# A graph network with two normalised residual blocks: order of layer 4's additions, place of layer 2's bias, size of the last unit of work, and places of setup work

### What does this kernel compute?

```python
def gcn_conv(x, src, dst, W, b, n):          # D^-1/2 (A+I) D^-1/2 X W + b
    xw = x @ W
    deg = segment_sum(ones, dst, n) + 1.0
    dinv = rsqrt(deg)
    msg = xw[src] * (dinv[src] * dinv[dst])[:, None]
    return segment_sum(msg, dst, n) + (dinv * dinv)[:, None] * xw + b

def block0(x):                               # three convolutions: "layers" 1 to 3
    h = relu(gcn_conv(x, W1, b1))
    h = relu(gcn_conv(h, W2, b2))
    return gcn_conv(h, W3, b3)

def block1(x):                               # "layer 4"
    h_self, h_neigh = x @ W_self, x @ W_neigh
    h_sparse = top_32_of_each_row(h_neigh)
    neigh = segment_sum(h_sparse[src], dst, n) / maximum(deg_without_loops, 1.0)[:, None]
    return h_self + neigh

x = layernorm(x + block0(x))
x = layernorm(x + block1(x))
```

### What was edited?

Seven parts:

- Layer 4 on VectorE: the results of chunks 0 and 1 are added to the residual tiles (`evacuate`) before either chunk is normalised. Chunks from 2 on are added and normalised unit by unit as before. VectorE's and GpSimd's loops over layer 4 are unrolled.
- Layer 4's chunks 4 and 6 are done in three units, two tiles, one tile and one tile, in place of two pairs (`units`). The last tile has a PSUM bank of its own (`APART`, bank 6).
- Layer 2's bias: six DMA transfers during layer 1 put three rows of root degrees into rows 125 to 127 of `AT`, at tile 0, and three rows of bias into the same rows of `X`. The high-part matmuls of tile 0 in layer 2 contract over 128 rows in place of 125. The two bias matmuls per chunk and VectorE's diagonals for them are gone.
- The first power on GpSimd covers one tile's degrees in place of four; the next covers tiles 2 to 4. VectorE's addition to the second set of degrees moves from before the second tile to before the third.
- `later_tables`: the splitting of `W2` and `W3` and five operations on the tables of reciprocal degrees move on VectorE from before the first chunk of layer 1 to behind its diagonals.
- TensorE's first two waits for a free bank (steps 0 and 4 of the counting loop) are gone.
- SyncE's stores of the output and its waits follow the units.

```diff
--- before.py
+++ after.py
@@ -74,7 +74,9 @@
 XA = 3
 
 SUMS = (((4, 21),), ((1, 4), (21, 24)), ((0, 1), (24, 25)))
-POWERS = ((1, 5), (5, 10), (10, 24))
+POWERS = ((1, 2), (2, 5), (5, 10), (10, 24))
+
+EARLY = 5
 
 FIRST = 3
 
@@ -122,6 +124,18 @@
 
 
 PAIRS = pairs_before(NC)
+
+
+def units(i):
+
+
+    nt = chunk(i)[1]
+    return [*pairs(nt)[:-1], (2, 3), (3, 4)] if i >= 4 and i % 2 == 0 else pairs(nt)
+
+
+def units_before(i):
+
+    return sum(len(units(c)) for c in range(i))
 
 
 def gnn(nc, x, src, dst, w1, b1, w2, b2, w3, b3, wself, wneigh, out):
...
@@ -490,6 +507,13 @@
                         reload(l, range(3))
                     if i == NC - 1:
                         reload(l, range(3, NC - 1))
+                    if l == 0 and i == 1:
+
+                        sp.wait_ge(s_dg, 1)
+                        for c, (sq, bq) in enumerate(((0, 0), (0, 1), (1, 0))):
+                            sp.dma_start(sum_rows[c][:, 0, :].rearrange("o (t n) -> o t n", n=TR),
+                                         sdT16[32 * sq:32 * sq + NT, :]).then_inc(s_bias, 16)
+                            sp.dma_start(X[TR + c:TR + c + 1, 0:D], BR[64 * bq:64 * bq + 1, 1, :]).then_inc(s_bias, 16)
                     if i < NC - 1:
                         sp.wait_ge(s_ph, NT * l + first_of(i) + nt)
                         sp.wait_ge(s_pl, NT * l + first_of(i) + nt)
...
@@ -587,15 +611,15 @@
             last.then_inc(s_pc, 1)
 
             for n, (a, b) in enumerate(POWERS):
-                pool.wait_ge(s_degc, min(n + 1, 2))
+                pool.wait_ge(s_degc, 1 if b <= EARLY else 2)
                 pool.tensor_tensor(dinv[:, a:b], deg[:, a:b], mhalf[:, a:b], ALU.pow).then_inc(s_pow, 1)
...
@@ -636,10 +660,8 @@
                     pool.tensor_tensor(hl[:, 1, :], neigh_row[o % 2], hl[:, 0, :],
                                        ALU.subtract).then_inc(s_pl, 1)
 
-            def layer4(i, k):
-                finish_rstd(chunk(i)[1], PAIRS + pairs_before(i))
-
-            chunks(pool, layer4)
+            for i in range(NC):
+                finish_rstd(units(i), PAIRS + units_before(i))
 
         @block.scalar
         def _(act):
@@ -906,7 +928,7 @@
 
 
             dve.wait_ge(s_dcol, 1)
-            c = POWERS[0][1]
+            c = EARLY
             dve.tensor_scalar(deg[:, 1:c], P[0:TR, DB, 1:c], 1.0, None, ALU.add).then_inc(s_degc, 1)
             dve.wait_ge(s_ident, 1)
             link(dve.tensor_copy(ident16[:, :], ident[:, 0:TR]))
@@ -925,6 +947,8 @@
             dve.wait_ge(s_pow, 1)
             for n, t in enumerate(ORDER):
                 if n == 1:
+                    dve.wait_ge(s_pow, 2)
+                if n == FIRST - 1:
                     dve.wait_ge(s_dcol, 2)
                     dve.tensor_scalar(deg[:, c:NT - 1], P[0:TR, DB + 1, c:NT - 1], 1.0, None,
                                       ALU.add).then_inc(s_degc, 1)
@@ -964,27 +988,9 @@
             link(dve.tensor_copy(BR[:, :, :], B12[:, :, :]))
             link(dve.tensor_tensor(BR[64:128, :, :], B12[64:128, :, :], BR[64:128, :, :], ALU.subtract))
 
...
             dve.tensor_reduce(blocksel[:, :], ident.rearrange("p (q t) -> p t q", q=4)[:, 0:NT, :],
                               axis=mybir.AxisListType.X, op=ALU.add)
 
...
             dve.wait_ge(s_sdt, 1)
             link(dve.tensor_copy(sdT16[:, :], P[:, 4, 0:TR]))
 
@@ -1017,6 +1023,27 @@
                 dve.scalar_tensor_tensor(hT[:, 1, :, 0:n], z, 0.0, hT[:, 0, :, 0:n],
                                          ALU.max, ALU.subtract).then_inc(s_h, 1)
 
+            def later_tables():
+
+                link(dve.tensor_scalar(W2p[:, :, 0, :], W[:, :, D:2 * D], WS, None, ALU.mult))
+                link(dve.scalar_tensor_tensor(W2p[:, :, 1, :], W[:, :, D:2 * D], WS, W2p[:, :, 0, :],
+                                              ALU.mult, ALU.subtract))
+
+                for k in range(HB):
+                    last = dve.tensor_scalar(W3p[k][:, 0, :], W3[:, k, :], WS, None, ALU.mult)
+                link(last)
+                for k in range(HB):
+                    last = dve.scalar_tensor_tensor(W3p[k][:, 1, :], W3[:, k, :], WS, W3p[k][:, 0, :],
+                                                    ALU.mult, ALU.subtract)
+                link(last)
+
+                link(dve.tensor_scalar(rdeg, deg, WS, None, ALU.mult))
+                link(dve.reciprocal(rdeg, rdeg))
+                link(dve.tensor_scalar(rneigh, deg, -1.0, 1.0, ALU.add, ALU.max))
+                link(dve.reciprocal(rneigh, rneigh))
+                link(dve.tensor_scalar(rdeg1, rdeg, 1.0 / WS1, None, ALU.mult))
+                dve.sem_inc(s_rd, 1)
+
             def layer1(i, k):
                 n = chunk(i)[1] * TR
                 b = 2 * (k % 2)
@@ -1024,20 +1051,18 @@
                 dve.tensor_tensor(hT[:, 1, :, 0:n], P[:, b:b + 2, 0:n], hT[:, 0, :, 0:n],
                                   ALU.subtract).then_inc(s_z, 1)
                 diagonals(i)
+                if k == 0:
+
+                    later_tables()
                 dve.wait_ge(s_w1x, i + 1)
                 rectify(i, 4, 0)
                 low_parts(i, k, 0)
 
             def layer2(i, k):
                 li = NC + i
-                if k != 1:
-                    dve.wait_ge(s_used, NC * li)
-                    diagonals(i)
                 dve.wait_ge(s_used, NC * (li + 1))
                 dve.wait_ge(s_wx, li)
                 rectify(i, 2 * ((NC + k) % 2), 1)
-                if k == 0:
-                    diagonals(1)
                 low_parts(i, k, 1)
 
             chunks(dve, layer1)
@@ -1054,10 +1079,19 @@
 
             chunks(dve, layer2)
 
-            def normalise(i, k, before, bank, scale, ready, apart=False):
-
-
-                t0, nt = chunk(i)
+            def evacuate(i, k, bank, scale, ready, h, a, b):
+
+                ready(h)
+                for j in range(a, b):
+                    p, side = (APART, 0) if (a, b) == (3, 4) else (bank + j // 2, j % 2)
+                    last = dve.scalar_tensor_tensor(ring_tile(k, j), P[0:TR, p, side * D:(side + 1) * D],
+                                                    scale[:, bass.ds(chunk(i)[0] + j, 1)], ring_tile(k, j),
+                                                    ALU.mult, ALU.add)
+                last.then_inc(s_aev, 1)
+
+            def normalise(i, k, before, bank, scale, ready, parts, apart=False):
+
+
                 base = done[0]
 
                 def finish(h, a, b):
@@ -1067,14 +1101,9 @@
                         dve.tensor_scalar(ring_tile(k, j), ring_tile(k, j), mv[0:TR, j, 0:1], rstd[0:TR, j:j + 1],
                                           ALU.subtract, ALU.mult).then_inc(s_ln, 1)
 
-                for h, (a, b) in enumerate(pairs(nt)):
-                    ready(h)
-                    for j in range(a, b):
-                        last = dve.scalar_tensor_tensor(ring_tile(k, j),
-                                                        P[0:TR, bank + j // 2, (j % 2) * D:(j % 2 + 1) * D],
-                                                        scale[:, bass.ds(t0 + j, 1)], ring_tile(k, j),
-                                                        ALU.mult, ALU.add)
-                    last.then_inc(s_aev, 1)
+                for h, (a, b) in enumerate(parts):
+                    if ready:
+                        evacuate(i, k, bank, scale, ready, h, a, b)
                     dve.wait_ge(s_aev, before + h + 1)
                     for j in range(a, b):
                         last = dve.bn_stats(stats[0:TR, j, :], ring_tile(k, j))
@@ -1099,7 +1128,8 @@
                     kc = c if k < 2 else k
                     dve.wait_ge(s_used, NC * (2 * NC + c + 1))
                     dve.wait_ge(s_xb, c + 1)
-                    normalise(c, kc, pairs_before(c), 2 * ((2 * NC + kc) % 2), dinv, lambda h: None)
+                    normalise(c, kc, pairs_before(c), 2 * ((2 * NC + kc) % 2), dinv, lambda h: None,
+                              pairs(chunk(c)[1]))
 
                 def base(j):
 
@@ -1158,12 +1188,30 @@
                     if k < 3:
                         dve.wait_ge(s_used, 3 * NC * NC + 4 * (NC - 1) + 1 + k + h * (k == 2))
                     else:
-                        dve.wait_ge(s_used, 3 * NC * NC + 2 * NC * (i - 1) + NC * (h + 1))
-
-                dve.wait_ge(s_xr[k % 2], len(ROWS) * (16 * (4 - k % 2) + 8 * (i + 2 - k % 2)))
-                normalise(i, k, PAIRS + pairs_before(i), 4 if k == 2 else 2 * ((3 * NC + k) % 2), rneigh, ready, k >= 2)
-
-            chunks(dve, layer4)
+                        dve.wait_ge(s_used, 3 * NC * NC + 4 * NC + NC * (units_before(i) - units_before(3) + h + 1))
+
+                def loaded(k):
+
+                    dve.wait_ge(s_xr[k % 2], len(ROWS) * (16 * (4 - k % 2) + 8 * (i + 2 - k % 2)))
+
+                def bank(k):
+
+                    return 4 if k == 2 else 2 * ((3 * NC + k) % 2)
+
+                if k == 0:
+
+                    loaded(0)
```

(61 more changed lines are left out.)

### Where does the old version spend its time?

The page is one execution under the profiler, slowest core; times in us unless marked ns, Lnnn a source line. Parts: engine busy times, 40 slices in busy tenths (PEclk is TensorE's granted clock), DMA queues, the critical chain, the costliest instruction groups (busy, mean ns, idle before and its releaser), DMA issues.

```text
span 849.0 us, 15726 instructions
## 1 busy us (share of the span) xinstructions
PE 795.6 (94%) x5205; PEld 556.9 (66%) x5205; DVE 450.9 (53%) x1441; ACT 220.3 (26%) x326; POOL 73.8 (9%) x133
## 2 busy tenths in 40 slices
PE   8876788889999999999999999999999999989996
PEld 5433444444564555547455547998999998989996
DVE  7999999998622211223122122267766876333222
ACT  4999999734110110101000000011111111000000
POOL 1000000002000000000000000123233222011000
PEclk9999999999999999999999999999999999999999
DMA  9000000001010000130100024112112242122210
GB/s 208 19 2 0 2 1 1 2 10 39 1 31 1 25 24 24 54 97 2 31 24 1 25 78 97 32 30 82 32 50 72 64 127 70 39 77 77 51 46 24
DMA packets 37693, 35.48 MB, mean 42 GB/s; under 512 B 3591, under 2 KB 37560, under 8 KB 37635
## 3 DMA queue, kind: packets, MB, share of 16 engines
q1 hardware_dynamic: 37219, 34.51, 15.7%
q10 hardware_dynamic: 416, 0.20, 0.1%
HBM read 19.77 MB, written 14.46 MB: 40 GB/s over the span
## 4 chain that ended last, share of the span: by engine, by line
PE 68%; DVE 23%; issue 4%; ACT 3%; POOL 1%; DVEq 0%; ACTq 0%; SPq 0%; POOLq 0%
PE P L1319 30%; PE P L1329 27%; DVE SX L888 13%; PE P L1385 4%; DVE lohot L885 4%; PE P L1440 3%; ACT AT L703 2%; PE P L1368 2%; DVE SX L1144 1%; DVE B L1138 1%; DVE SX L1073 1%; PE P L1428 1%; DVE stats L1080 1%; PE P L1242 1%; PE P L1180 1%
## 5 line engine op out<-in xcount | busy, mean ns | idle before, releaser
L1329 PE MATMUL P<-SX,AT 125*125 125x256 f16 x2500 | 276.8, 273 | 2.2 <-DVE SX L1073 2.2
L1329 PEld LDWEIGHTS P<-SX,AT 125*125 (+1 forms) x2500 | 273.6, 137 | 3.8 <-issue 2.4
L1319 PE MATMUL P<-AT,SX 125*128 (+2 forms) x1400 | 269.8, 352 | 0.3 <-DVE SX L940 0.3
L1319 PEld LDWEIGHTS P<-AT,SX 125*128 125x128 f16 x1400 | 127.5, 97 | 135.1 <-DVE SX L940 0.5
L1293 PE MATMUL P<-SX,lohot 128*128 128x500 f16 x548 | 146.5, 393 | 37.8 <-DVE SX L888 21.5
L888 DVE TENSOR_SCALAR SX<-SX 128x500 f16<-128x500 f16 x548 | 148.4, 345 | 1.0 <-PE P L1293 0.9
L1293 PEld LDWEIGHTS P<-SX,lohot 128*128 128x128 f16 x548 | 75.9, 144 | 107.8 <-issue 88.9
L1005 DVE SCALAR_TENSOR_TENSOR SX<-P,tabs,SX 125x256 f16<-125x256 f32 (+1 forms) x50 | 20.9, 478 | 129.3 <-ACT SX L735 129.3
L703 ACT ACTIVATE AT<-P 128x1000 f16<-128x1000 f32 x79 | 78.2, 990 | 30.5 <-PE P L1293 30.4
L735 ACT ACTIVATE SX<-P,tabs 125x256 f16<-125x256 f32 (+1 forms) x50 | 19.8, 475 | 243.5 <-PE P L1385 243.5
L708 ACT ACTIVATE P<-zero 128x1000 f32<-128x1000 f32 x75 | 75.5, 1007 | 6.9
(11 more groups left out here) (164 smaller groups left out, 380.2 us busy)
## 6 DMA issues: line engine op xcount, KB each, us to landing
SX<-xparts SPq DMA_DIRECT2D x15, 448.0 KB
SX<-in_x SPq DMA_DIRECT2D x12, 448.0 KB
xparts<-SX SPq DMA_DIRECT2D x10, 448.0 KB
base<-SX SPq DMA_DIRECT2D x25, 112.0 KB
SX<-base SPq DMA_DIRECT2D x6, 448.0 KB
out<-SX SPq DMA_DIRECT2D x12, 224.0 KB
xparts<-SX SPq DMA_DIRECT2D x23, 112.0 KB
SX<-xparts SPq DMA_DIRECT2D x15, 52.0 KB
```

The source lines that it names most:

```text
L1319: last = pe.matmul(P[:, 2 * (k % 2) + h, 0:nt * TR], lhs, rhs, start=first and u == 0 and a == 0, stop=final and u == n - 1 and a == 1)
L1329: last = pe.matmul(P[0:TR, bank + j // 2, (j % 2) * D:(j % 2 + 1) * D], lhs, rhs, start=first and u == 0 and a == 0 and j % 2 == 0, stop=f ...
```

### What were the times without the change?

| what | value |
|---|---|
| median of 3 runs | 852.62 us (851.47 to 853.06) |
| profiled execution: its own time / span of the core | 851.3 us / 849.0 us |
| TensorE matmul (PE) busy | 795.6 us (94%), 5205 matmuls |
| VectorE (DVE) busy | 450.9 us (53%) |
| ScalarE (ACT) busy | 220.3 us (26%) |
| GpSimd (POOL) busy | 73.8 us (9%) |
| chain that ended last, by engine | PE 68%, DVE 23%, issue 4%, ACT 3%, POOL 1% |
| granted TensorE clock | 0.996 of full speed |
| L1024, VectorE, low part of a chunk, 128x1000 | 1087 ns mean, 7 times |
| L703, ScalarE, copy of 128x1000 | 990 ns mean, 79 times |

### What did the forecast say?

TensorE, busy 94% of the span, was taken as the limit in all four aggregations. Gains of 1.3 + 0.2 + 2.6 + 2.2 + 1.25 + 0.3 = 7.85 us led to a forecast of 844.8 us, range 843.0 to 847.0.

### Faster or slower?

Change in run time: -0.73%.

The median went from 853.06 us (7 runs, 851.47 to 855.88) to 847.95 us (7 runs, 844.22 to 850.21); the ratio, which is taken over all these runs and so isn't the quotient of the two medians (0.9940), is 0.9927, with a 95% interval of 0.9902 to 0.9952. The change makes the kernel faster by 0.7 to 1.0%. The first seven times lie in two groups, three of 844.22 to 845.25 us with a granted TensorE clock of 0.996 to 0.998 of full speed, and four of 847.95 to 850.21 us with 0.987 to 0.989; where in the kernel the clock of these four was lower, no trace shows.

What follows compares the result with a forecast made beforehand.

Steps and rivals of the forecast that it cites:

- moving the tables: Setup, first chunk of layer 1: later weights and tables go behind VectorE's diagonals, cutting TensorE's 1.67 us wait; 1.3 us gained.
- The bias: Layer 2: fourteen bias matmuls go, twelve of 500 columns at 0.212 us; three more rows cost nothing; 2.6 us gained.
- Layer 4's order: Start of layer 4: chunk 1 added directly after chunk 0, ending before the matmuls do; TensorE's 2.2 us wait goes.
- The tail: End of layer 4: last chain of one tile, not a pair, gives 1.25 us; half the store perhaps 0.3 us.
- The first power: Setup, GpSimd's first power on degrees: gives 0.1 us, since TensorE is still on degree sums.
- Leaving out TensorE's first two waits for a bank: Setup, TensorE's counting loop: dropping these waits gives another 0.1 us.
- The feared slower outcome: Layer 1: six row transfers queue ahead of chunk 1's store; some 10 us return, 855 us; slower had chance 0.02.

### Why was the prediction right, and what it left out?

The prediction was 844.8 us, within 843.0 to 847.0, from 7.85 us of gains. The ratios came to 0.9927 and 0.9905 in two sets of runs, about 6.2 and 8.1 us of 853. From the 852.62 us that the prediction started from, these are 846.4 and 844.5 us, both inside the range; the plain median of the first set, 847.95, lies 0.95 above it, and four of its seven executions, of 847.95 to 850.21 us, had a lower granted clock than the three others (0.987 to 0.989 against 0.996 to 0.998). By the profiles, from the first matmul of layer 1 to the end, the change gave 6.5 us (645.0 to 638.5). So the gains in layer 2, in layer 4 and in the tail were right in mechanism and size. One term was sized too large, moving the tables, by 0.35 us, and a loss of 1.2 us in layer 3 was left out. Together these are 1.5 us, and the range left 2.2 us above the forecast.

**The main cause of the gain** is TensorE's time in three places, each shown by undoing it. The fourteen bias matmuls of layer 2 gave 2.62 us, and putting them back cost 2.62. Adding chunk 1 before normalising chunk 0 removed TensorE's wait of 2.21 us; with the old order it was 2.21 us again. The single last tile shortened the tail by 1.6 to 1.8 us. Of the 2.62 us of the bias some 1.2 to 1.4 were lost again in layer 3, for the reason below.

**The bias.** The prediction took 0.212 us for a matmul of 500 columns from the pace of the chain, not the 0.37 us of the single instruction, and said that three more rows cost nothing: 2.6 us, measured 2.62. The Trainium skill, "TensorE: Matmul & The Clock Gate", section "Wait — 56ns, not 53.3ns?", gives the columns divided by 2.4 GHz plus about 2.5 ns; for 500 columns that makes 211 ns, an estimate from the page's figure, and the trace agrees with 0.212. The longer matmuls cost nothing that shows: 100 matmuls of a chunk took 21.18 us with them, again 0.212 each. Taking the durations of the single instructions would have given 5 us.

**Layer 4's order.** Predicted 2.2 us, for a wait of TensorE for chunk 1's addition. That wait, 2.21 us, is gone, and the last 1114 matmuls of layer 4 took 121.63 us in place of 124.05 with the wait, 2.42 less. The reasoning, that the additions would end before the matmuls do, held: they ended at 748.7 us and the matmuls ran through.

**The tail.** Predicted 1.25 us for the chain behind the last matmul, of one tile in place of two, and 0.3 for its smaller store. With pairs put back these came to 1.25 and 0.35 us.

**The setup, mis-sized.** The prediction gave moving the tables 1.3 us: TensorE's wait of 1.67 us for the diagonals nearly gone, less a slight delay of rectifying. It is 0.95 us, which undoing the move showed. The wait fell to 0.28 us, but the 3.8 us of tables then held the rectifying until 233.29 us where the product had ended near 232.7, and the second product waited 0.45 us. Both effects had been named; the second was sized too small. The first power gave about 0.25 us, as TensorE's wait of 0.25 us ahead of layer 1 went (0.1 predicted). Leaving out TensorE's first two waits for a bank gave nothing that shows (0.1 predicted): the first counting matmul still began 0.49 us behind the matmul ahead of it, now held by VectorE's one-hot where SyncE had held it for 0.48 us.

**What the prediction missed: layer 3.** It had no term for layer 3, as if what layer 2 saves shifted it as a whole. It grew by 1.2 us. TensorE fetches its instructions in packets of 16,384 bytes over the transfer engines, 35 in a profile. Without the bias matmuls its stream was some 22 instructions shorter, and one fetch moved from 2.4 us ahead of chunk 0's last base store to 0.6 us behind it. Two of the store's 30 landing events then came 1.1 and 1.3 us later than the last of the other 28, at 3.03 and 3.19 us behind its issue. The load of residual tiles that waits for them went out at 3.20 us in place of 1.96, and TensorE waited 1.9 us for chunk 2's tiles in place of 0.8. With 24 idle instructions added to TensorE's stream, far ahead of layer 3, these were 1.95 and 0.8 us again and layer 3 took 195.4 us in place of 196.6. This rests on one profile of each kernel, but the eight fall apart without exception: three with the fetch ahead of the store and 195.1 to 195.4 us, five with it behind and 196.5 to 198.7. In the profiles with the old order in layer 4 and with pairs the wait was 2.4 us, and the clock granted behind it was the lower one for a while: 32 matmuls of the chain took 5.16 and 4.53 us in place of 3.49. There layer 3 took 198.4 and 198.7 us, and the net gain of the bias part is gone.

**The feared slower outcome** was the six row transfers delaying a store that ScalarE and TensorE wait for, with 855 us. It didn't come: TensorE shows no wait for ScalarE in layer 1, and from 235.8 us to layer 2 the work took 0.13 us longer.

**The setup's start.** The time to the first counting matmul was 1.4 us longer in the profile after than in that before. The change doesn't bring it: seven profiles of changed kernels, with the same instructions up to there, have it at 18.5 to 22.4 us, and the kernel before at 18.3. It follows TensorE's pace. Where it was latest, at 21.6 and 22.4 us, a block of twelve matmuls ahead of it took 3.51 us in place of 2.10. Where it was earliest, at 18.3 and 18.5, a matmul near 7 us had taken 0.39 us in place of 0.61.

**What stays open.** With one profile of the kernel before, a small shift of that start by the change isn't excluded. Nor do the times alone show the cost in layer 3: with the longer stream the median was 844.31 us and without it 845.16, with intervals that overlap. Where the four slower executions of the first set lost their time isn't known, in the setup, behind the wait in layer 3 or elsewhere. That the fetch delays a share of the store is shown; how the two meet on the transfer engines, and whether the same thing slows SyncE's issues, wasn't tested.

### What carries over to other kernels?

Count a removed matmul at the pace of the stream it stands in, and a removed wait at its length in the trace, if the engine's next work is ready; both held here within 0.2 us in the stretch itself. Where one tile's transfer chain ends just ahead of a busy engine's need, compare its slack after any edit, even one far upstream: a stream that is a few instructions longer or shorter moves the instruction fetches, and a microsecond on a store comes back as a wait. When an order of additions and normalising is free, first do what frees the bank that the next matmul waits for.

### What did the runs show of the hardware that was not expected?

An instruction fetch disturbs other transfers. In all eight profiles each of SyncE's issues of over 1.0 us after 400 us stood beside the start of a 16 KB fetch, within 0.5 us (577.06 beside 576.8 and 616.81 beside 616.8 with the change, 792.02 beside 792.0 before it), apart from one of 1.07 us at 514 to 518 us that is the same transfer in all. An issue mostly takes 0.3 to 0.4 us, and these took up to 1.87. The Trainium skill, "Runtime: NRT & Kernel Launch", section "Instruction fetch mechanics", calls the cost of crossing a block mostly hidden. For TensorE itself the trace agrees, since its matmuls run on through the fetch at 576.8 us; for a load that waits for the store beside it the runs show 1.2 to 1.7 us. It is a small share of the store that is late, 2 of 30 landing events, and the whole store counts as landed with the last of them.

The clock early in the setup differs between executions of the same instructions, and moves all behind it. The 128x512 matmul near 7 us took 0.39 us in three of the eight profiles, that of before among them, and 0.61 in the five others, and by 10 us all were at 0.61 to 0.63. After that they part again. With the old order in layer 4 the granted clock stood at 0.50 of full speed from 10 to 24 us, where the kernel before had 0.51 from 9 to 12 and 0.96 from 12 to 18. The first counting matmul then began at 21.57 and 18.27 us. What decides it isn't shown.
